# An early-fusion transformer on one core: the waits that hold the scatter of rows into expert groups back to the pace of the shared expert are taken out

## The chip, the cores and the metric

The kernel runs on one core of a Trainium2 chip. The metric is the device time in microseconds (us) of one execution, lower is better. Engines are called by their short names: PE (TensorE), ACT (ScalarE), DVE (VectorE), POOL (GpSimd) and SP (SyncE, which here only issues transfers). Each has its own instruction stream, and they meet only through semaphores that one raises and another waits for.

## The reference, cut to what matters

The model has two layers over 8768 tokens (16 sequences of 548) of 128 features. The change lies in the last block, the feed-forward of layer 1. Cut to its core:

```python
flat = layernorm(x.reshape(S, C))
h_shared = swiglu(flat @ shared_in_w.T)
out_shared = h_shared @ shared_out_w.T + shared_out_b
g_idx = argmax(flat @ group_gate_w.T + group_bias)          # one of 2 groups for each token
e_sel = (flat @ expert_gate_w.T).reshape(S, 2, 4)[token, g_idx] + expert_bias[g_idx]
topv, topi = top_k(softmax(e_sel), 2)                       # 2 of the group's 4 experts
topv = topv / (topv.sum() + 1e-8)
h_expert = swiglu(flat @ expert_in_w.T)
routed = cnt @ expert_out_bias
for e in range(8):
    routed = routed + comb[:, e:e+1] * (h_expert @ expert_out_weight[e].T)
return x + out_shared + routed
```

`comb` holds a token's two weights at its two experts, `cnt` a one there.

## The kernel before

Everything of the last block is in `mix_experts`. Tokens lie as columns in `H` (the residual) and `F` (the normalised tokens), in 69 tiles of 128. It has three parts, which overlap.

**Staging.** For each of 69 tiles, PE transposes `F` (L2638) and ACT copies it to `stage` (`keep_stage`, L2771, 18 groups of up to four tiles); DVE works out for each token its place in a list that has group 0's tokens at the front and group 1's at the back (`route`), and writes its expert weights and its own number behind its 128 features. POOL then sends each tile's 128 rows to their places in `by_group` in device memory, by 69 indirect transfers (L2887), each of which raises `placed` when it has landed. Once all have landed, POOL raises `grouped`.

**The shared expert**, in 23 chunks of three tiles (384 tokens). Each number is split in two parts, so a product takes three matmuls (`split_matmul`, L91 to L93). For chunk c: DVE and ACT split the tokens (`tokens_high` L2776, `tokens_low` L2906), PE makes `mx_a` and `mx_b` (`project`), ACT takes the silu (L2782), DVE multiplies (`hide`, L2912) and both split the result (L2788, L2916); PE turns the counts (L2667, kept by ACT in L2794) and sums the output and the bias in `mx_e` (`finish`, whose last matmul is L2678 and raises `y_done`). DVE adds this to `H` (`add`, L2921), which raises `added`; PE turns the sum back to rows (`turn_rows`, L2685), ACT keeps them (`keep_rows`, L2800, raises `rows_out`), and SP stores them in `out` (L2618). PE's order is written out by hand: `project(c+1, 0)`, `turn_rows(c-1)`, `project(c+1, 1)`, `turn_cnt(c+1)`, `finish(c)`. `turn_rows` waits for `added`, so that PE stands when an `add` is late.

**The group experts.** SP loads the rows of `by_group` in 18 chunks of up to four tiles (L2610); the first four loads stand in its queue behind the store of chunk 19 and a wait for `grouped`. PE turns, projects and multiplies by the four experts of a tile's group; ACT and DVE sum the weighted results (L2832, L2950), and POOL adds each tile's 128 rows to `out` by an indirect transfer that adds (L2897, 70 of them).

The change is in POOL's stream. Before tile 0, 4, 8, ... it waits until the four tiles of that group are in `stage`, and from tile 8 on also for a number of `added`: tile 8 waits for the first `add`, tile 12 for the second, tile 68 for the sixteenth.

Of the kernel before, what the change touches and what calls it, by code (L numbers as in the profile page):

```python
# [2549 lines left out]
def mix_experts(nc, k, x, H, F, GL, high, low, grouped_d, out):  # L2550

    with ExitStack() as st:
# [49 lines left out]
        @block.sync  # L2602
        def _(sp):
            def load(c):
                t, n = CHUNKS2[c]
                if c >= LOADS:
                    t0, n0 = CHUNKS2[c - LOADS]
                    for j in range(t0, t0 + n0):
                        sp.wait_ge(sent[j % RING], 16 * (j // RING) + 16)
                sp.dma_start(tiles[c % LOADS][:, 0:n, :],  # L2610
                             grouped_d[t * P:(t + n) * P, :].rearrange("(t p) d -> p t d", p=P)).then_inc(loaded[c % LOADS], 16)

            sp.dma_start(order[:], x["order"]).then_inc(order_in, 16)
            for c in range(CHUNKS):
                sp.wait_ge(rows_out, c + 1)
                whole = min(CT, (NT - c * CH) // P)
                at = c * CH
                sp.dma_start(out[at:at + whole * P, :].rearrange("(t p) d -> p t d", p=P), rows[c % 2][:, 0:whole, :]).then_inc(stored[c % 2], 16)  # L2618
                rest = min(CH, NT - at) - whole * P
                if rest:  # L2620
                    sp.dma_start(out[at + whole * P:NT, :], rows[c % 2][0:rest, whole, :]).then_inc(stored[c % 2], 16)
                if c == LOAD_AFTER:
                    sp.wait_ge(grouped, 1)
                    for early in range(LOADS):
                        load(early)
            for c in range(LOADS, len(CHUNKS2)):
                load(c)
            for p in range(RING):
                sp.wait_ge(sent[p], 16 * len(range(p, GTILES, RING)))
# [248 lines left out]
        @block.gpsimd  # L2878
        def _(pool):
            pool.wait_ge(placed_at, 1)  # L2880
            pool.wait_ge(combined, 2)
            for t in range(TILES):
                if t % 4 == 0:
                    pool.wait_ge(staged, t // 4 + 1)
                    if t >= 8:
                        pool.wait_ge(added, t // 4 - 1)
                nc.gpsimd.indirect_dma_start(out=grouped_d, out_offset=bass.IndirectOffsetOnAxis(ap=place_i[:, t:t + 1], axis=0),  # L2887
                                             in_=stage[:, t, :], in_offset=None, bounds_check=GTILES * P - 1,
                                             oob_is_err=False).then_inc(placed, 16)
            pool.wait_ge(placed, 16 * TILES)  # L2890
            pool.sem_inc(grouped, 1)
            for p in range(2):
                pool.wait_ge(stored[p], 16 * len(range(p, CHUNKS, 2)) + 16 * (p == (CHUNKS - 1) % 2))
            for j in range(GTILES):
                pool.wait_ge(weighed, j + 1)
                ids = tiles[j // GT % LOADS][:, j % GT, GROW - 1:GROW].bitcast(I32)
                nc.gpsimd.indirect_dma_start(out=out, out_offset=bass.IndirectOffsetOnAxis(ap=ids, axis=0),  # L2897
                                             in_=R[j % RING], in_offset=None, bounds_check=NT - 1, oob_is_err=False,
                                             compute_op=ALU.add).then_inc(sent[j % RING], 16)
# [292 lines left out]
```

## Time and profile before

| | |
|---|---|
| median of 3 runs | 1675.02 us (1675.01 to 1675.83) |
| the profiled execution | 1675.83 us, of which its span from the first to the last instruction is 1674.0 us |
| busy over the span | PE 1299.4 us (78%), DVE 1038.5 (62%), ACT 793.2 (47%), POOL 874.0 (52%) |
| mean granted clock of TensorE | 0.898 |
| L2887, POOL, 69 transfers | 69.5 us busy, 1007 ns each, 69.3 us idle before them |
| L2897, POOL, 70 transfers | 109.0 us busy, 1557 ns each, 84.7 us idle before them |

How to read it: busy shares are means over stages with different limits. In the rows of the trace a line has the start and the length in us, the engine, the line of the kernel, the operation, what it writes and reads, and in brackets how long the engine had stood idle and what ended that. An SPq line is a transfer as SP issues it. The ends of matmuls are modelled from their sizes, their starts are recorded.

### The profile page before, as it was taken

The numbers are of one execution on the slowest core, as the hardware profiler recorded it, in microseconds if no ns is written. First come the engines' busy times: TensorE is split into PE (matmuls) and PEld (weight loads), VectorE is DVE, ScalarE is ACT, GpSimd is POOL, SyncE is SP. The second block draws the span as 40 slices with busy tenths as digits, with TensorE's granted clock in tenths as the row PEclk, the third lists the DMA queues.
The fourth block names the chain that finished last, engine by engine and source line by source line (L and its number), as shares of the span: only waits on it lengthen the run. The fifth ranks groups of instructions, "written<-read, shape, count | busy, mean of one in ns | idle before, by whom it ended". The sixth has DMA issues, their size and how long they took to land. (4 is left out here: it accounts for less than half of the span.)

```text
span 1674.0 us, 27269 instructions
## 1 busy us (share of the span) xinstructions
PE 1299.4 (78%) x8667; PEld 915.8 (55%) x8667; DVE 1038.5 (62%) x1935; ACT 793.2 (47%) x1425; POOL 874.0 (52%) x880
## 2 busy tenths in 40 slices
PE   7689999999854332786645767888898887889997
PEld 5577777777533221665533552333333566677775
DVE  4866666666377782111115798888887465457786
ACT  4244545554434220232213276787786655455443
POOL 2555555555320033788875417777771526615766
PEclk9899999999975565899978788999999989999999
DMA  5160000000001032444446000000000402223443
GB/s 181 61 260 1 0 0 0 0 0 0 1 1 27 1 109 63 85 93 81 83 54 206 15 2 1 2 0 0 0 0 2 156 21 75 81 72 46 57 60 41
DMA packets 84738, 81.05 MB, mean 48 GB/s; under 512 B 18441, under 2 KB 73314, under 8 KB 83258
## 3 DMA queue, kind: packets, MB, share of 16 engines
q1 hardware_dynamic: 57757, 60.24, 11.3%
q0 software_dynamic: 26176, 19.40, 8.5%
q8 instruction: 47, 0.77, 0.2%
q10 hardware_dynamic: 720, 0.32, 0.1%
q14 instruction: 38, 0.31, 0.1%
HBM read 46.36 MB, written 39.64 MB: 51 GB/s over the span
## 5 line engine op out<-in xcount | busy, mean ns | idle before, releaser
L2002 PE MATMUL at_slot<-at_qm,at_ks 128*128 128x512 bf16 (+1 forms) x640 | 161.9, 387 | 39.4 <-DVE at_ks L2149 14.9
L2897 POOL DMA_INDIRECT out_h<-ff_tokens x70 | 109.0, 1557 | 84.7 <-DVE ff_tokens L2950 65.1
L530 PE MATMUL ga_kv<-ga_kern,ga_v 128*128 128x274 f32 x512 | 132.3, 400 | 14.0 <-ACT ga_kern L619 12.4
L2089 ACT ACTIVATE at_clip<-at_slot,at_four 128x1024 bf16<-128x1024 f32 (+1 forms) x96 | 106.9, 1113 | 35.6 <-PE at_slot L2002 33.8
L1472 POOL DMA_INDIRECT moe_sums<-ex_y,slot_sums x69 | 108.4, 1571 | 26.8 <-issue 21.0
L2223 DVE TENSOR_SCALAR at_clip<-at_slot 128x1024 bf16<-128x1024 f32 (+1 forms) x96 | 115.9, 1217 | 2.5 <-PE at_slot L2002 1.6
L530 PEld LDWEIGHTS ga_kv<-ga_kern,ga_v 128*128 128x128 f32 x512 | 92.4, 189 | 37.7 <-ACT ga_kern L619 20.3
L682 POOL TENSOR_TENSOR ga_rot<-ga_by_cos,ga_by_sin 128x274 f32<-128x274 f32 x64 | 48.5, 758 | 113.5 <-DVE ga_by_sin L726 113.4
L611 ACT ACTIVATE ga_rot<-ga_rot 128x274 f32<-128x274 f32 x128 | 55.1, 432 | 109.5 <-POOL ga_rot L682 97.4
L2887 POOL DMA_INDIRECT by_group<-mx_stage,mx_place_i x69 | 69.5, 1007 | 69.3 <-ACT mx_stage L2771 30.5
L2002 PEld LDWEIGHTS at_slot<-at_qm,at_ks 128*128 128x128 bf16 (+1 forms) x640 | 40.5, 97 | 113.9 <-issue 101.1
L2145 POOL TENSOR_SCALAR sa_qkv<-sa_qkv 128x548 f32<-128x548 f32 x48 | 44.9, 936 | 106.4 <-ACT sa_qkv L2101 105.8
L1513 PE MATMUL ex_ps_y<-ex_down,ex_hid 128*128 128x128 f32 (+1 forms) x600 | 89.5, 301 | 14.0 <-ACT ex_hid L1544 13.8
L1562 DVE TENSOR_SCALAR ex_share<-ex_rows,owner_sb 128x1 f32<-128x1 f32 x31 | 6.6, 214 | 148.6 <-PE ex_ps_y L1514 125.2
L1513 PEld LDWEIGHTS ex_ps_y<-ex_down,ex_hid 128*128 128x128 f32 (+1 forms) x600 | 82.6, 208 | 19.2 <-ACT ex_hid L1544 17.9
L1544 ACT ACTIVATE ex_hid<-ex_ps_up,cols_sb 128x274 f32<-128x274 f32 (+1 forms) x96 | 43.4, 489 | 104.5 <-PE ex_ps_up L1500 78.1
L1456 POOL DMA_INDIRECT ex_rows<-token_rows,slot_tokens x69 | 67.4, 976 | 39.4 <-issue 20.7
L2153 POOL TENSOR_SCALAR at_qm<-at_qs,at_headmask 128x548 bf16<-128x548 bf16 x120 | 86.6, 742 | 1.7 <-DVE at_qs L2149 1.7
L1398 POOL DMA_INDIRECT expert_slots<-ct_ids,ct_row x20 | 19.7, 986 | 120.6 <-DVEq L1297 116.0
L2950 DVE SCALAR_TENSOR_TENSOR ff_tokens<-mx_e,ff_tokens 128x128 f32<-128x128 f32 x210 | 72.0, 349 | 15.7 <-ACT ff_tokens L2832 10.7
L2089 ACT ACTIVATE down_b<-at_slot,at_four 128x1024 bf16<-128x1024 f32 (+1 forms) x48 | 53.4, 1113 | 17.7 <-PE at_slot L2002 17.3
L758 DVE TENSOR_TENSOR ga_ukv<-ga_kv,ga_u 128x548 f32<-128x548 f32 x32 | 23.3, 729 | 58.1 <-PE ga_kv L511 58.1
(483 smaller groups left out, 3911.4 us busy)
## 6 DMA issues: line engine op xcount, KB each, us to landing
moe_sums<-ga_zeros SPq DMA_DIRECT2D x8, 1152.0 KB, 13.4
ln_rows<-moe_sums SPq DMA_DIRECT2D x34, 256.0 KB, 3.0
ex_down<-in_down SPq DMA_DIRECT2D x32, 192.0 KB
by_group<-in_blank SPq DMA_DIRECT2D x1, 4655.0 KB
ff_tokens<-by_group SPq DMA_DIRECT2D x17, 266.0 KB, 3.3
token_rows<-ct_rows SPq DMA_DIRECT2D x17, 256.0 KB
out_h<-mx_rows SPq DMA_DIRECT2D x22, 192.0 KB
H<-in_text SPq DMA_DIRECT2D x4, 1024.0 KB, 10.7
```

Of the source, the lines that this page charges most:

```text
L530: last = nc.tensor.matmul(kv[:, e, 0:HALF], v[p][:, mt + 2 * side, e * P:(e + 1) * P], kern[(p + g) % 2][:, side, :], start=mt == 0 and si ...
L611: last = nc.scalar.activation(r[:, side], r[:, side], ACT.Relu)
L1456: nc.gpsimd.indirect_dma_start(out=rows[t % NR][:], out_offset=None, in_=rows_d, in_offset=bass.IndirectOffsetOnAxis(ap=gather_idx[:, t:t ...
L1472: nc.gpsimd.indirect_dma_start(out=sums, out_offset=bass.IndirectOffsetOnAxis(ap=scatter_idx[:, t:t + 1], axis=0), in_=y[t % YR][:], in_of ...
L1513: nc.tensor.matmul(out, hid[e % 2][0:m, f, at:at + P], down[e % 2][0:m, f, :], start=opens and f == 0, stop=False)
L2002: last = nc.tensor.matmul(to[r0:r0 + r, g % 2, :].rearrange("p (s n) -> p s n", s=2), ks[m][:, t * P:t * P + r], qm[m][:, 2 * g:2 * g + 2, ...
L2089: nc.scalar.activation(to[0:r], of[0:r], ACT.Relu, bias=four[0:r], scale=-1.0).then_inc(by_act, 1)
L2153: return eng.tensor_scalar(qm[m][:, h, :], qs[:], headmask[:, h:h + 1], 1.0, ALU.mult, ALU.mult)
L2223: nc.vector.tensor_scalar(to[0:r], of[0:r], 4.0, None, ALU.min).then_inc(by_dve, 1)
L2887: nc.gpsimd.indirect_dma_start(out=grouped_d, out_offset=bass.IndirectOffsetOnAxis(ap=place_i[:, t:t + 1], axis=0), in_=stage[:, t, :], in ...
L2897: nc.gpsimd.indirect_dma_start(out=out, out_offset=bass.IndirectOffsetOnAxis(ap=ids, axis=0), in_=R[j % RING], in_offset=None, bounds_chec ...
L2950: nc.vector.scalar_tensor_tensor(r, part(e), share(e), r, ALU.mult, ALU.add).then_inc(acc if e < 3 else weighed, 1)
```

## The change

It takes two lines out of POOL's stream. The waits for `staged`, the order of the transfers and all that the other engines do stay as they are.

```diff
             for t in range(TILES):
                 if t % 4 == 0:
                     pool.wait_ge(staged, t // 4 + 1)
-                    if t >= 8:
-                        pool.wait_ge(added, t // 4 - 1)
                 nc.gpsimd.indirect_dma_start(out=grouped_d, out_offset=bass.IndirectOffsetOnAxis(ap=place_i[:, t:t + 1], axis=0),
                                              in_=stage[:, t, :], in_offset=None, bounds_check=GTILES * P - 1,
                                              oob_is_err=False).then_inc(placed, 16)
```

## Rows read from the trace of the kernel before

**Rows 1.** The page's first line: the profiled execution.

```profile
span 1674.0 us, 27269 instructions
```

**Rows 2.** Busy time, instructions, granted clock, DMA share and GB/s by stretch.

```profile
1376.70:1478.30 101.60, 81.66 (x421) 67.34 (x422) 51.45 (x97) 51.35 (x114) 62.11 (x62) 0.93 0.24 73
1478.30:1497.20 18.90, 18.66 (x106) 15.30 (x105) 12.78 (x26) 12.39 (x28) 0.00 (x0) 1.00 0.14 43
1502.00:1650.00 148.00, 146.82 (x661) 116.59 (x662) 115.90 (x271) 70.80 (x148) 93.21 (x60) 1.00 0.40 54
```

The columns of Rows 2 are the stretch in us from the span's start, its length, then busy us and number of instructions of PE, of PE's weight loads, of DVE, of ACT and of POOL, and TensorE's granted clock as a share of 2.4 GHz.

**Rows 3.** Eight of POOL's 69 scatters (L2887) in order of time.

```profile
1367.19 1.12 POOL L2887 DMA_INDIRECT by_group<-mx_stage,mx_place_i  x1 [30.53 <-ACT mx_stage L2771]
...
1376.35 0.97 POOL L2887 DMA_INDIRECT by_group<-mx_stage,mx_place_i  x1 [0.30 <-issue]
...
1381.99 0.97 POOL L2887 DMA_INDIRECT by_group<-mx_stage,mx_place_i  x1 [0.30 <-issue]
1387.08 0.97 POOL L2887 DMA_INDIRECT by_group<-mx_stage,mx_place_i  x1 [4.11 <-DVE H L2921]
...
1413.75 0.97 POOL L2887 DMA_INDIRECT by_group<-mx_stage,mx_place_i  x1 [0.30 <-issue]
1417.61 1.00 POOL L2887 DMA_INDIRECT by_group<-mx_stage,mx_place_i  x1 [2.88 <-DVE H L2921]
...
1462.87 0.97 POOL L2887 DMA_INDIRECT by_group<-mx_stage,mx_place_i  x1 [0.30 <-issue]
...
1474.44 0.97 POOL L2887 DMA_INDIRECT by_group<-mx_stage,mx_place_i  x1 [0.45 <-issue]
```

**Rows 4.** POOL's waits from 1366 to 1500 us: total, times, longest.

```profile
POOL by_group L2887 <- DVE H L2921: 14.8, 4, 5.0
```

**Rows 5.** Ten of DVE's 23 adds (L2921), one for each chunk, in order of time.

```profile
1376.73 0.56 DVE L2921 TENSOR_TENSOR H<-H,mx_e 128x384 f32<-128x384 f32 x1 [0.40 <-issue]
...
1385.69 0.55 DVE L2921 TENSOR_TENSOR H<-H,mx_e 128x384 f32<-128x384 f32 x1
...
1408.54 0.55 DVE L2921 TENSOR_TENSOR H<-H,mx_e 128x384 f32<-128x384 f32 x1
...
1416.21 0.55 DVE L2921 TENSOR_TENSOR H<-H,mx_e 128x384 f32<-128x384 f32 x1 [3.14 <-remote]
...
1439.05 0.55 DVE L2921 TENSOR_TENSOR H<-H,mx_e 128x384 f32<-128x384 f32 x1
...
1446.68 0.55 DVE L2921 TENSOR_TENSOR H<-H,mx_e 128x384 f32<-128x384 f32 x1 [3.10 <-remote]
...
1457.64 0.55 DVE L2921 TENSOR_TENSOR H<-H,mx_e 128x384 f32<-128x384 f32 x1
...
1467.46 0.55 DVE L2921 TENSOR_TENSOR H<-H,mx_e 128x384 f32<-128x384 f32 x1
...
1478.25 0.55 DVE L2921 TENSOR_TENSOR H<-H,mx_e 128x384 f32<-128x384 f32 x1
...
1497.19 0.55 DVE L2921 TENSOR_TENSOR H<-H,mx_e 128x384 f32<-128x384 f32 x1
```

**Rows 6.** Matmuls that raise a semaphore, and ACT instructions that wait for one.

```profile
1412.34 0.33 PE L2678 MATMUL mx_e<-mx_cnt_turned,ff_out_bias_low 9*128 9x384 f32 x1
...
1442.86 0.33 PE L2678 MATMUL mx_e<-mx_cnt_turned,ff_out_bias_low 9*128 9x384 f32 x1
...
1462.70 0.34 PE L93 MATMUL mx_b<-mx_f,ff_shared_in_low 128*128 128x384 f32 x1
...
1465.32 0.49 ACT L2782 ACTIVATE mx_silu<-mx_a 128x384 f32<-128x384 f32 x1 [2.98 <-remote]
...
1482.05 0.33 PE L2678 MATMUL mx_e<-mx_cnt_turned,ff_out_bias_low 9*128 9x384 f32 x1
...
1482.48 0.48 ACT L2794 ACTIVATE mx_cnt_turned<-mx_t 9x384 fp32r<-9x384 f32 x1 [0.16 <-PE mx_e L2678]
```

**Rows 7.** SP's first loads of the grouped rows (four together).

```profile
1495.93 2.48 SPq L2610 DMA_DIRECT2D ff_tokens<-by_group  x4
```

## The prediction, made before the changed kernel was run

> **What bounds the kernel now.** I began with the page's totals [rows 1] and went to the only stage that the change touches, the 23 chunks of the shared expert, which run beside POOL's scatter. Three views carry the argument. The busy times by stretch [rows 2] compare the chunk loop beside the scatter with the same loop just behind it. The reader is to see that PE is busy 81.66 of 101.60 us in the first and 18.66 of 18.90 in the second, where POOL does nothing. The adds in order of time [rows 5] give the loop's pace: sixteen chunks from 1376.73 to 1478.25, which is 6.35 us a chunk, and then four from 1478.25 to 1497.19, which is 4.74. So the loop loses 101.5 - 16 x 4.74 = 25.7 us while the scatter runs. The chain of waits that ends last runs through this loop without a break, so each microsecond lost or won there is one of the kernel. POOL's own rows [rows 3] show the scatter: 69 transfers, the first at 1367.19, the last over at 1475.41.
>
> What the loop loses its time to is seen where one engine answers another. Behind the scatter the last matmul of `finish` ends at 1482.05 + 0.33 = 1482.38 and ACT's next instruction that needs it starts at 1482.48, 0.1 us later [rows 6]. Beside the scatter the same matmul ends at 1412.67 and DVE's add starts at 1416.21, after 3.1 us of idling; and again 1443.19 and 1446.68 [rows 5, 6]. The matmul that releases the silu ends at 1463.04, the silu starts at 1465.32 [rows 6]. What PE has done is known to the others up to 3.5 us late, PE then runs out of work before `turn_rows`, and the chunk takes 7.6 to 9.8 us. Answers of ACT and DVE show no such delay. I call this a jam. I do not know its mechanism; it is there only while POOL scatters.
>
> **The change part by part.** It removes sixteen waits for `added` from POOL's stream (before tiles 8, 12, ... to 68) and adds nothing.
>
> First, what POOL gains. Four of the waits hold it for 14.8 us in all, the longest 5.0 [rows 4]. The others hold it for a fraction of a microsecond or not at all. Tiles 0 to 7, which have no such wait, start 9.16 us apart from the first to the last [rows 3], so a step without it is 1.31 us. 68 steps from 1367.19 make the last one start at 1456.2 and end at 1457.2, and now it ends at 1475.4: the scatter is over 18.2 us sooner. This by itself is worth nothing. Its end is waited for by SP's first loads alone, and these start at 1495.93, 20.5 us after the last transfer was issued, because they stand behind the store of chunk 19 [rows 7]. The cover is that store, which goes with the chunk loop. It would take a loop more than 20 us faster, and a scatter that had not moved, for the end of the scatter to matter. What POOL does next (L2897) waits for work of the last part, at 1515, so nothing queued behind the removed waits is short of time.
>
> `stage` is all written at 1367, since POOL's first transfer waits for its last ACT copy [rows 3], so the waits for `staged` that stay hold nothing.
>
> Second, what the loop loses or wins, which decides. Of the old 101.5 us the scatter will fill 80.5 (1376.7 to 1457.2), more densely. If a chunk takes T in it, the loss is 80.5 x (1 - 4.74 / T), against 25.7 now. No row shows the loop beside a scatter without pauses for so long, so T has to be bounded:
>
> - Nothing lost beside the scatter (T = 4.74): -25.7 us. Against it stands every chunk of the old stretch.
> - The pace stays what it is on the average, T = 6.35: loss 20.5, so -5.2 us.
> - Each of the transfers costs what it costs now, however dense: 25.7 / 62 is 0.41 us for each of the 62 in the stretch [rows 2], and the sum is 0.
> - The pace of the chunks in which a jam met a POOL that had run without pause: 1408.54 to 1416.21 and 1439.05 to 1446.68, mean T = 7.65 [rows 5]: loss 30.6, so +4.9 us.
> - The pace of the two longest, 1376.73 to 1385.69 and 1457.64 to 1467.46, mean T = 9.39: loss 39.9, so +14.2 us.
>
> I take T = 7.65. The reason is where the jams end. POOL's transfer of 1413.75 is issued by 1414.72, POOL then waits for `added`, and DVE gets its answer at 1416.21, 1.49 us later; the transfer of 1462.87 is issued by 1463.84, POOL waits, and ACT gets its answer at 1465.32, 1.48 us later [rows 3, 5, 6]. So in each a jam ends about the same short time after POOL has gone quiet, and POOL goes quiet because the jam keeps `added` back. The removed waits are thus a brake: the loop's own lateness stops what makes it late. Without them a jam must clear beside a running POOL. It can do so: the four chunks from 1416.21 to 1439.05, with a pause only at their start, take 5.7 us each [rows 5]. So I do not take the longest.
>
> The Trainium skill speaks against this ("SBUF — State Buffer", section "SBUF: two separate sides"): it says that the ports of the engines and those of the transfers are disjoint, so that neither can slow the other, and that PE and ACT never wait for anyone. By that rule a denser scatter would do no harm. The trace does not agree for this stage: 6.35 us a chunk beside the scatter, 4.74 behind it [rows 5], with PE's answers late [rows 6]. It agrees for the last part, where POOL is busy 93.21 of 148 us with transfers and PE still 146.82 [rows 2].
>
> The sum: +4.9 us in the loop, 0 at the scatter's end, 0 in the last part. The profiled execution has a span of 1674.0 and a time of 1675.83, so its own forecast is a span of about 1678.9 and a time of 1680.7. The median of the runs is 0.8 us lower, at 1675.02, and I forecast against it: 1680.0 us.
>
> **The rivals.**
>
> 1. No change that can be measured. The price is one for each transfer and not for their crowding: the same 69 are issued, they cost the same 25.7 us, only earlier. For it speaks that the step between transfers inside a run is the same 1.3 us before and after, so that only the pauses go; against it, that the pace just behind a pause is better than that before the next. It gives 1675.0.
> 2. Faster, because the loop is slowed by the time that the scatter runs, at the rate of now. The scatter is 18.2 us shorter, and the loop runs at 4.74 sooner: -5.2 us, 1669.8. It decides if T stays under 6.96 (where the loss in 80.5 us is 25.7). For it: the mean pace includes the pauses' own stalls, which would go. Against it: the pauses stand at the end of jams, not at their start.
> 3. Much faster: the jams are made by the pauses, by the restart of POOL and by PE's clock, which is at 0.93 in the stretch and at 1.00 behind it [rows 2]. Between the loss of nothing (-25.7) and rival 2; with T = 5.6, which the chunk behind the pause at 1467.46 comes near (two chunks from there to 1478.25 take 5.4 each [rows 5]), it is 80.5 x 0.154 = 12.4 lost, -13.3 us, 1661.7. The last part speaks for it, since POOL's transfers do not hurt PE there [rows 2]; but those are fewer for the time, 60 in 148 us against 62 in 101.6.
> 4. Slower still: jams clear only when POOL is quiet. T = 9.39 gives +14.2 us, 1689.2, and a loop that stands until the scatter ends would lose more.
>
> **How the numbers follow.** I call 0.2% (3.4 us) what a measurement of this kernel can tell from no change. My forecast (about 1680.0) has 0.32, rival 4 0.10, rival 1 0.30, rival 2 0.18, rival 3 0.10. Slower is 0.32 + 0.10 = 0.42, no change 0.30, faster 0.28. The chances of both signs are large, so the range goes from rival 2 to rival 4: 1668 to 1690, which leaves rival 3 and the worst of rival 4 out. The likeliest case's own range is 1678.5 to 1685.
>
> **What would show it.** Right: the last L2887 ends near 1457; POOL has no wait for DVE in it; SP's first loads still stand behind the store of chunk 19; the adds come 7 to 8 us apart until the scatter ends and 4.7 behind it; waits of DVE and ACT for late answers of PE sum to more than now; everything from 1502 on is the old course moved later by 5 us. Wrong: adds at 6 us or less beside the scatter (rivals 2 and 3), or as many microseconds lost as before in a shorter time (rival 1). The weakest step is the pace that I took for a loop beside a POOL without pauses, since only two chunks carry it, and both ended in a pause.

## The result, and the profile after

The change makes the kernel slower by 3%: 1728.86 us (median of 4 runs, 1727.73 to 1729.5) against 1675.42 in the same session, ratio 1.0305 with a 95% interval of 1.0285 to 1.0325. The sign was forecast, the size was not: 1680.0 was the forecast, and the range ended at 1690. In `mix_experts` all lines behind the edit are two lower: L2887 is L2885 now, L2921 is L2919.

First the busy times by stretch of the changed kernel, with the columns of [rows 2]: the chunk loop beside the scatter, just behind it, later, and the last part.

```profile
1377.00:1457.10 80.10, 17.84 (x74) 15.16 (x75) 7.82 (x14) 7.61 (x16) 61.20 (x63) 0.58 0.18 58
1468.10:1474.90 6.80, 6.25 (x21) 5.16 (x22) 3.11 (x8) 2.51 (x6) 0.00 (x0) 0.52 0.09 29
1480.20:1499.10 18.90, 18.67 (x105) 15.31 (x104) 12.78 (x25) 12.52 (x29) 0.00 (x0) 1.00 0.14 43
1556.00:1704.00 148.00, 146.15 (x657) 115.77 (x658) 115.50 (x270) 70.63 (x148) 92.93 (x60) 1.00 0.40 55
```

Beside the scatter PE is busy 17.84 of 80.10 us. In [rows 2] it was 81.66 of 101.60. The third row and the last part are those of before. The row just behind the scatter is not: PE is busy 6.25 of 6.80 us there, but at a granted clock of 0.52, close to the lower of its two levels (1.2 GHz). PE had issued nothing for 48 us not long before, with the clock at 0.50:

```profile
1404.00:1452.00 48.00, 0.00 (x0) 0.00 (x0) 1.11 (x2) 1.50 (x3) 36.72 (x38) 0.50 0.18 58
```

The first and last of POOL's 69 scatters and its waits in this stretch:

```profile
1368.44 1.12 POOL L2885 DMA_INDIRECT by_group<-mx_stage,mx_place_i  x1 [27.80 <-ACT mx_stage L2771]
...
1456.16 0.97 POOL L2885 DMA_INDIRECT by_group<-mx_stage,mx_place_i  x1 [0.30 <-issue]
```

```profile
POOL by_group L2885 <- ACT mx_stage L2771: 27.8, 1, 27.8
POOL by_group L2885 <- issue: 20.7, 68, 0.3
```

POOL does what was forecast: no wait for DVE, and it is done at 1457.1 in place of 1475.4. The adds stand beside those of [rows 5]:

```profile
1377.02 0.56 DVE L2919 TENSOR_TENSOR H<-H,mx_e 128x384 f32<-128x384 f32 x1 [0.28 <-PE mx_e L2678]
...
1391.22 0.56 DVE L2919 TENSOR_TENSOR H<-H,mx_e 128x384 f32<-128x384 f32 x1 [4.84 <-remote]
...
1452.19 0.55 DVE L2919 TENSOR_TENSOR H<-H,mx_e 128x384 f32<-128x384 f32 x1 [27.88 <-remote]
...
1468.05 0.55 DVE L2919 TENSOR_TENSOR H<-H,mx_e 128x384 f32<-128x384 f32 x1
...
1499.14 0.55 DVE L2919 TENSOR_TENSOR H<-H,mx_e 128x384 f32<-128x384 f32 x1
```

Two chunks get done in the 75 us from 1377.02 to 1452.19. From 1377.02 to 1499.14 there are nine; at 4.74 us each they would take 42.7 us, they take 122.1, and so 79.4 are lost where the old loop lost 25.7. The difference is 53.7 us. The first add is 0.3 us later than before (1377.02 against 1376.73) and the last one 54.1 (1558.77 against 1504.65); the spans differ by 54.8. Of the 79.4 us, 65.7 are lost in the first two chunks and 11.1 in the third (1452.19 to 1468.05, 15.9 us long). The next takes 6.84 us with PE busy nearly all the time, at the lower clock of the row above, and the one behind it 5.31 us; that is 2.7 us more.

What the adds wait for is PE's word. The view is the timeline of PE and ACT:

```profile
1396.97 0.33 PE L2678 MATMUL mx_e<-mx_cnt_turned,ff_out_bias_low 9*128 9x384 f32 x1
...
1401.92 0.52 PE L93 MATMUL mx_b<-mx_f,ff_shared_in_low 128*128 128x384 f32 x1
...
1452.80 0.90 PE L2685 MATMUL mx_t<-ident_sb,H 128*128 128x128 f32 x3 [50.35 <-issue]
```

```profile
1405.29 0.49 ACT L2800 ACTIVATE mx_rows<-mx_t 128x384 f32<-128x384 f32 x1 [4.70 <-remote]
1422.09 0.49 ACT L2782 ACTIVATE mx_silu<-mx_a 128x384 f32<-128x384 f32 x1 [16.31 <-remote]
...
1452.25 0.48 ACT L2794 ACTIVATE mx_cnt_turned<-mx_t 9x384 fp32r<-9x384 f32 x1 [28.52 <-remote]
...
1463.39 0.49 ACT L2782 ACTIVATE mx_silu<-mx_a 128x384 f32<-128x384 f32 x1 [10.25 <-remote]
```

The third chunk's last matmul ends at 1397.30. The add that waits for it starts at 1452.19, 54.9 us later. The projection behind it ends at 1402.44 (the row of 1401.92), and its silu starts at 1463.39, 61.0 us later. PE itself has issued all that it may by 1402.4 and stands for 50 us at `turn_rows`, which waits for that add. What it has finished becomes known in the order in which it finished it, one piece at a time: the rows of chunk 1 at 1405.29, a projection at 1422.09, the third chunk's sum at 1452.2 and the next projection at 1463.39. In the kernel before, the latest word for which an engine stood came 5.5 us after its matmul: the silu of 1465.32 in [rows 6] is that of this projection, and not of the matmul of 1462.70 as the prediction has it.

```profile
1459.51 0.34 PE L93 MATMUL mx_b<-mx_f,ff_shared_in_low 128*128 128x384 f32 x1
```

In the changed kernel the chain of waits shows the same pieces, none of which belongs to work of an engine:

```profile
1401.20 21.41 issue
1423.72 28.44 another core or an unknown queue
1453.14 10.22 another core or an unknown queue
```

SP's first loads, to be set beside [rows 7], are 53.9 us later. They still stand behind the store of chunk 19, and the scatter has long ended:

```profile
1549.83 2.77 SPq L2610 DMA_DIRECT2D ff_tokens<-by_group  x4
```

### The profile page after: what moved, and what is told of

Its sections match the earlier page's. It is cut to its first block and busy times, and to the rows that moved or that the text cites. A ratio compares the mean times of both kernels' runs of the same rounds, so it can differ in the third digit from the quotient of the medians.

```text
span 1728.8 us, 27253 instructions
## 1 busy us (share of the span) xinstructions
PE 1310.2 (76%) x8667; PEld 925.3 (54%) x8667; DVE 1039.7 (60%) x1935; ACT 792.7 (46%) x1425; POOL 871.9 (50%) x880
## 3 DMA queue, kind: packets, MB, share of 16 engines
q0 software_dynamic: 26176, 19.40, 8.2%
## 5 line engine op out<-in xcount | busy, mean ns | idle before, releaser
L1513 PE MATMUL ex_ps_y<-ex_down,ex_hid 128*128 128x128 f32 (+1 forms) x600 | 95.0, 313 | 15.6 <-ACT ex_hid L1544 14.3
L2002 PEld LDWEIGHTS at_slot<-at_qm,at_ks 128*128 128x128 bf16 (+1 forms) x640 | 40.5, 97 | 114.0 <-issue 101.4
L1513 PEld LDWEIGHTS ex_ps_y<-ex_down,ex_hid 128*128 128x128 f32 (+1 forms) x600 | 87.3, 218 | 21.8 <-ACT ex_hid L1544 19.1
L2885 POOL DMA_INDIRECT by_group<-mx_stage,mx_place_i x69 | 68.0, 985 | 48.5 <-ACT mx_stage L2771 27.8
L2089 ACT ACTIVATE down_b<-at_slot,at_four 128x1024 bf16<-128x1024 f32 (+1 forms) x48 | 53.4, 1113 | 17.8 <-PE at_slot L2002 17.3
L2685 PE MATMUL mx_t<-ident_sb,H 128*128 128x128 f32 x66 | 12.7, 305 | 62.1 <-issue 59.4
```

The costliest lines, as they stand in the source:

```text
L1513: nc.tensor.matmul(out, hid[e % 2][0:m, f, at:at + P], down[e % 2][0:m, f, :], start=opens and f == 0, stop=False)
L2002: last = nc.tensor.matmul(to[r0:r0 + r, g % 2, :].rearrange("p (s n) -> p s n", s=2), ks[m][:, t * P:t * P + r], qm[m][:, 2 * g:2 * g + 2, ...
L2089: nc.scalar.activation(to[0:r], of[0:r], ACT.Relu, bias=four[0:r], scale=-1.0).then_inc(by_act, 1)
```

## The experiments

Three questions were open: what ends a jam, what in the scatter makes it, and whether a better brake than the old one exists. All edits are in POOL's loop over the tiles. "Before" on these chips is 1677.5 to 1678.6 us (medians of each call), with single runs from 1671.0 to 1683.6, so single times are read with some 5 us of care and the adds are read first. The scatter also starts at different times in the traces, from 1362.9 to 1368.7, so its length tells more than its end.

**Pauses of other kinds.**

```diff
                     if t >= 8:
-                        pool.wait_ge(added, t // 4 - 1)
+                        pool.wait_ge(placed, 16 * t)            # own_pause
```

> The waits for the adds are replaced: from tile 8 on POOL waits, before each fourth tile, until all its own earlier scatters have landed. The chunk loop has no part in this brake. Theory A (late semaphores of TensorE are let through when POOL's stream of transfers goes quiet, whatever made it quiet): sixteen pauses of 1 to 2 us are enough, no standing of tens of microseconds, time within 1665 to 1685 us. Theory B (only the loop's own progress can brake it, since a pause must last until the jam is over): short pauses do not clear jams, the loop stands for long again, 1700 us or more.

1672.48 us, ratio 0.9959 [0.9945, 0.9974]. The loop takes no part in this brake, and its loss is gone. Busy by stretch, POOL's waits, and SP:

```profile
1377.00:1457.00 80.00, 78.64 (x438) 64.47 (x438) 53.78 (x102) 53.03 (x119) 45.58 (x44) 1.00 0.26 80
```

```profile
POOL by_group L2887 <- DMA by_group<-mx_stage,mx_place_i: 37.2, 16, 3.8
```

```profile
1488.42 2.02 SPq L2610 DMA_DIRECT2D ff_tokens<-by_group  x4
```

PE is busy 78.64 of 80 us, and the adds from 1378.5 to 1473.2 come 4.7 us apart. Sixteen pauses of 2 us each keep the jams away. The gain is mostly not cashed: the scatter now ends at 1487 and the loads wait for `grouped` until 1488.42, so that the last add comes 22.9 us after the one before it (2.8 in the changed kernel). The time is in theory A's range, and theory B's (1700 us or more) falls. But no long jam ever forms here, so this run shows that short pauses prevent jams, not that they end one. own_every_16 below settles that.

`one_in_four` keeps the old wait for `added` before tiles 8, 24, 40 and 56 alone:

> Of the sixteen waits for the adds only four are kept, before tiles 8, 24, 40 and 56. Theory A (a jam ends soon after POOL goes quiet, and one that begins lasts until then): each of the four ends one jam, the loop stands up to 16 steps of 1.31 us (21 us) between them, 1685 to 1715 us. Theory C (the number of pauses does not matter, a single one prevents the standing): 1675 us like before.

1707.15 us, ratio 1.0167 [1.0144, 1.019]. This is in theory A's range; theory C falls. Adds are up to 25.6 us apart, and at three of the kept waits the scatters are 21, 11 and 14 us apart. There PE's late word comes 3.4, 2.4 and 2.6 us after POOL's last transfer was issued. The jam clears each time and comes again.

`by_projected` waits before each tile from 4 on for `projected` of number `t // 2 + 1`:

> POOL's waits are tied more closely to the loop: before each tile from 4 on it waits for the projection number t//2 + 1 that TensorE has finished, so that a single late semaphore of TensorE stops POOL within two tiles instead of within a few. Theory A: jams are ended sooner than before, the loop loses 10 to 20 us beside the scatter in place of 25.7: 1660 to 1672 us. Theory B (the loss of before is a price of each transfer, not of jams): 1675 us as before, within 0.2%.

1672.83 us, ratio 0.9961 [0.9946, 0.9976], a little above the range of theory A. The adds beside the scatter are still 4.4 to 9.8 us apart, 6.3 on the average, and fifteen chunks lose 22.7 us where theory A had 10 to 20: a brake that follows the delay acts when the delay is there. `both` has the old waits, and own landings awaited before each eighth tile:

> The waits for the adds of the kernel before, and besides the wait for its own landings before each eighth tile. If both brakes act on the same jams, the loop is not better than in own_every_8 (adds at 5.6 us on the average, 1670 us); if a jam that own_every_8 lets begin is cut short by the wait for the adds, they come at 5.0 to 5.4 us and the time is 1660 to 1668 us.

1665.78 us, ratio 0.9923 [0.9901, 0.9944], adds 5.5 us apart on the average. The eighth-tile waits alone gave 0.9953 [0.9936, 0.9971] (own_every_8 below). The two intervals overlap, so whether the brakes add up is not shown.

**How long a run may be.** The wait for its own landings before each fifth, sixth, eighth and sixteenth tile:

```diff
+                if t >= 8 and t % 6 == 2:                       # own_every_6
+                    pool.wait_ge(placed, 16 * t)
```

> As own_pause, but POOL waits for its own landings only before each eighth tile. In own_pause the adds came 4.7 us apart beside the whole scatter, but its sixteen pauses of 1.85 us over the step of 1.28 made the scatter end at 1488, and the loads of the last part waited 22 us for it. Eight pauses should end it near 1467, when the loop is at its twentieth chunk. Theory A (the jam builds up over some ten transfers and a short quiet clears it): adds 4.7 us apart, no wait for the loads, 1648 to 1655 us. Theory F (runs of eight are too long, jams begin in them): adds at 5 to 6 us, 1655 to 1675 us.

> The same with runs of sixteen transfers. Theory A: a jam begins near the tenth transfer of a run (in the kernel before, delays began 7 to 11 us after each restart) and ends with the run: the loop loses some 8 us in each of four runs, 1665 to 1690 us. If runs of sixteen stay clean, the number of transfers is not what fills up, and the time is below 1655 us.

> POOL waits for its own landings before each fifth tile from 8 on. By rate the runs so far order as follows: 2.1 us a transfer (spaced) and 1.8 (own_pause) leave the adds 4.7 us apart, 1.54 (own_every_8) 5.6, 1.4 (own_every_16) and 1.28 (the changed kernel) stand. Here a transfer comes each (5 x 1.28 + 1.85) / 5 = 1.65 us and the scatter ends near 1476. Theory G (the mean rate of indirect transfers decides, with a limit between 1.54 and 1.8): adds at 4.7 to 5.0 us, loads wait some 8 us, 1652 to 1662 us. Theory K (the length of a run decides): runs of five are already too long for some chunks, adds at 5.2 us or more, 1660 to 1675 us.

> The same before each sixth tile: 1.59 us a transfer, the scatter ends near 1471. Theory G: adds at 4.7 to 5.3 us, 1650 to 1665 us. Theory K: between own_every_5 and own_every_8, adds at 5.3 us or more, 1662 to 1675 us.

| run | adds beside the scatter, from the second on | scatter ends (its length) | us | ratio |
|---|---|---|---|---|
| own_pause (4) | 4.7 us apart | 1487.1 (124.2) | 1672.48 | 0.9959 |
| own_every_5 | 4.7 | 1479.9 (116.8) | 1664.42 | 0.9927 [0.991, 0.9943] |
| own_every_6 | 5.1 | 1479.4 (114.0) | 1658.27 | 0.9882 [0.9865, 0.9898] |
| own_every_8 | 5.8, up to 8.3 | 1476.0 (107.3) | 1670.56 | 0.9953 [0.9936, 0.9971] |
| own_every_16 | up to 28.5 | 1464.0 (96.7) | 1715.78, one run | |

So both sides of the bargain are seen: few pauses leave jams, many pauses move the scatter's end past the loop. own_every_16 misses its expectation (1665 to 1690). Its four pauses are of the same kind as those of own_pause, yet they do not end the jams:

```profile
1409.91 0.97 POOL L2887 DMA_INDIRECT by_group<-mx_stage,mx_place_i  x1 [0.30 <-issue]
1413.03 0.97 POOL L2887 DMA_INDIRECT by_group<-mx_stage,mx_place_i  x1 [2.15 <-DMA by_group<-mx_stage,mx_place_i]
```

POOL is quiet for 2.15 us here. The projection that ended at 1401.96 is known at 1413.55, with POOL at work again, and the sum that ended at 1415.79 only at 1430.61. So theory A is right for short delays only: once a jam is long, a short pause does not clear it, and the quiet must last, as it did in one_in_four. The kernel with runs of eight starts its jams inside a run and never gets long ones. Theory F, not A, described it. Runs of five have the adds of theory G and, since some pauses took up to 2.6 us over the step and not 1.85, the time of theory K; runs of six have the adds and the time of theory G.

**What in the transfers does it.** Each of these is the changed kernel but for one thing. None of them groups the rows, so their outputs are not the kernel's; the loop beside the scatter is what they are read for.

```diff
-                nc.gpsimd.indirect_dma_start(out=grouped_d, out_offset=bass.IndirectOffsetOnAxis(ap=place_i[:, t:t + 1], axis=0),
-                                             in_=stage[:, t, :], in_offset=None, bounds_check=GTILES * P - 1,
...
+                nc.gpsimd.dma_start(grouped_d[t * P:(t + 1) * P, :], stage[:, t, :]).then_inc(placed, 16)     # pool_direct
...
+                nc.gpsimd.indirect_dma_start(out=narrow_d, out_offset=bass.IndirectOffsetOnAxis(ap=place_i[:, t:t + 1], axis=0),
+                                             in_=stage[:, t, 0:16], in_offset=None, bounds_check=GTILES * P - 1,   # narrow
...
+                nc.gpsimd.indirect_dma_start(out=grouped_d, out_offset=bass.IndirectOffsetOnAxis(ap=stage[:, t, GROW - 1:GROW].bitcast(I32), axis=0),   # ordered
```

> Without the waits, and each of the 69 indirect scatters is a direct transfer of the same 128 rows from POOL's queue, to consecutive rows of the same tensor; the order of the rows is left out. Theory D (the indirect descriptors, with their reads of the places, hold the semaphores up): no jam, adds 4.7 to 5.5 us apart, time near 1650 us. Theory E (any stream of transfers that POOL issues back to back does it): the loop stands as in the changed kernel, about as long as the stream runs.

> The changed kernel, but each scattered row is 16 numbers instead of 133, into a tensor of its own; the rows of the last part are left out, so only the loop beside the scatter is to be compared. Theory I (the bytes moved hold the semaphores up): no jam, adds 4.7 us apart. Theory J (the making of 128 indirect descriptors for each transfer holds them up, whatever they move): the loop stands for tens of microseconds as in the changed kernel.

> The changed kernel, with indirect transfers whose places are the tokens' own numbers, so that the rows land in device memory one after the other as in pool_direct; the grouping is left out. Theory L (scattered addresses in device memory make the transfers hold the semaphores up): no jam, adds 4.7 us apart. Theory J (the indirect transfer's own work in POOL, wherever the rows go): the loop stands for tens of microseconds as in the changed kernel.

pool_direct: 1648.86 us (one run). POOL issues the same bytes more than twice as fast, and PE loses nothing, neither in the 24.8 us in which the stream still runs (first row) nor over the whole stretch:

```profile
1377.00:1401.80 24.80, 24.41 (x138) 20.02 (x137) 16.68 (x32) 16.57 (x38) 24.77 (x47) 1.00 0.55 168
1377.00:1457.00 80.00, 78.83 (x440) 64.63 (x439) 54.04 (x102) 53.20 (x119) 24.77 (x47) 1.00 0.28 84
...
1367.92 2.12 POOL L2885 DMA_DIRECT2D by_group<-mx_stage  x4
```

Four transfers in 2.12 us is 0.53 us each, and each raises `placed` by 16 as the indirect ones do. Over the whole execution both kernels move 26176 packets in the queue `software_dynamic`, which is POOL's. So neither the bytes nor the number of packets or of completion signals holds PE's back. narrow: 1724.43 us (one run), an eighth of the bytes, and the loop stands all the same:

```profile
1372.31 0.56 DVE L2921 TENSOR_TENSOR H<-H,mx_e 128x384 f32<-128x384 f32 x1 [0.40 <-PE mx_e L2678]
...
1410.38 0.55 DVE L2921 TENSOR_TENSOR H<-H,mx_e 128x384 f32<-128x384 f32 x1 [23.73 <-remote]
...
1460.93 0.56 DVE L2921 TENSOR_TENSOR H<-H,mx_e 128x384 f32<-128x384 f32 x1 [6.95 <-remote]
```

ordered: 1727.08 us (one run), two chunks from 1374.6 to 1451.0: the addresses are not it. Theories D and J hold, E, I and L fall: it is something that only the indirect transfer does. What part of it is not shown.

**Rate, or running dry.** Here a fill of a scratch tile stands behind each scatter. In `spaced` POOL waits for the fill (256 columns); in `spaced_small` the fill has four columns and nothing waits for it; in the `even_` kernels POOL waits only for the fill before, long done. Nothing waits for a landing.

```diff
                                              oob_is_err=False).then_inc(placed, 16)
+                if t > 0:
+                    pool.wait_ge(spaced, t)
+                nc.gpsimd.memset(spacer[:], 0.0).then_inc(spaced, 1)                       # even_short: 256 columns
```

> The changed kernel, but POOL clears a scratch tile of 256 columns after each scatter and waits for that, so that the transfers come further apart (an estimate: 1.8 to 2.2 us instead of 1.28) and POOL never waits for a landing. Theory G (the rate of indirect transfers decides): no jam, adds 4.7 us apart, and the time is set by the scatter's end, 1650 to 1690 us. Theory H (the stream must be let run dry): the loop stands as in the changed kernel, 1720 us or more.

> The changed kernel, with a small fill of four columns of a scratch tile behind each scatter and no wait at all: the transfers come apart evenly by the step of 1.28 us and the fill (an estimate: 0.2 to 0.4 us), and never run dry. Theory G: if the step comes out at 1.6 us or more, adds 4.7 to 5.3 us apart and 1650 to 1665 us; at 1.5 us or less the loop is held like in own_every_8 or worse. Theory H (the stream must be let run dry from time to time): the loop stands, 1700 us or more, at either step.

> The changed kernel, with a fill of a 128 x 256 scratch tile behind each scatter, which took 0.33 us in the run spaced, and a wait only for the fill before, long done. The transfers should come evenly, 1.5 to 1.7 us apart (an estimate from 0.97 + 0.33 and the 0.3 between). Theory G (the mean rate decides, limit between 1.54 and 1.65): adds at 4.7 to 6 us, the scatter ends near 1475, 1652 to 1675 us. Theory H (the queue must run dry, as it does behind the waits for landings): long standing, 1700 us or more.

> The same with twice as many columns in the fill: 1.8 to 2.1 us a transfer. Theory G: adds 4.7 us apart and the time set by the scatter's end, 1670 to 1690 us. Theory H: a transfer lands 1.1 to 2.2 us after its start, so that the queue runs dry here on most steps; clean too. If it is not clean, a pause behind which nothing is outstanding is what counts.

> As even_short with a fill of 128 columns: a step of 1.3 to 1.36 us. If delay builds up only when transfers come faster than some limit and drains when they come slower, the loss here is somewhere between the changed kernel's (53 us) and none, 1665 to 1720 us; if any break in the stream is enough, adds at 4.7 us and 1650 us.

> As even_short with a fill of 192 columns: a step of 1.36 to 1.42 us. Limit above it: adds at 5 to 7 us, 1655 to 1690 us. Limit below it: adds at 4.7 us, the scatter ends before the loop needs it, 1646 to 1652 us.

| run | step: median, mean | adds beside the scatter, from the second on | us |
|---|---|---|---|
| the kernel before | 1.28, 1.58 | up to 9.8 us apart | 1675.42 |
| the changed kernel | 1.28, 1.29 | up to 61.0 | 1728.86 |
| spaced_small | 1.28, 1.36 | up to 42.8 | 1729.18, ratio 1.0305 [1.0288, 1.0323] |
| even_128 | 1.36, 1.40 | up to 35.1 | 1717.02, one run |
| even_192 | 1.41, 1.43 | up to 15.7 | 1696.34, one run |
| even_short | 1.46, 1.56 | 4.7 | 1654.01, ratio 0.9854 [0.9832, 0.9876] |
| even_long | 1.68, 1.74 | 4.7 | 1666.25, one run |
| spaced | 2.07, 2.10 | 4.7 | 1687.87, one run |

The fill of spaced_small fitted into the 0.3 us between two scatters and left the usual step at 1.28 us. So it tells the rate and the running dry not apart, but it shows that a fill by itself is no remedy. The others form a curve: the longest gap shrinks from 61.0 us to 15.7 as the usual step goes from 1.28 to 1.41 us, and the loss is gone at 1.46. From there on only the later end of the scatter costs. even_192 (1696.34 us, expected at most 1690) and even_long (1666.25, expected at least 1670) lie outside their expected times; their adds say which theory fits. These rows of even_192 and even_short differ by 0.06 us in the fill and by 29 us of PE's time:

```profile
1426.32 0.97 POOL L2887 DMA_INDIRECT by_group<-mx_stage,mx_place_i  x1 [0.17 <-issue]
1427.29 0.27 POOL L2892 MEMSET mx_spacer<- 128x192 f32 x1
1427.73 0.97 POOL L2887 DMA_INDIRECT by_group<-mx_stage,mx_place_i  x1 [0.16 <-issue]
...
1377.00:1457.00 80.00, 50.49 (x233) 41.52 (x231) 27.43 (x51) 27.07 (x59) 70.77 (x113) 0.81 0.22 71
```

```profile
1421.92 0.97 POOL L2887 DMA_INDIRECT by_group<-mx_stage,mx_place_i  x1 [0.16 <-issue]
1422.89 0.33 POOL L2892 MEMSET mx_spacer<- 128x256 f32 x1
1423.38 0.97 POOL L2887 DMA_INDIRECT by_group<-mx_stage,mx_place_i  x1 [0.17 <-issue]
...
1377.00:1457.00 80.00, 79.49 (x440) 64.59 (x439) 53.98 (x103) 53.11 (x119) 71.59 (x103) 1.00 0.28 85
...
1471.56 2.02 SPq L2610 DMA_DIRECT2D ff_tokens<-by_group  x4
```

Theory G, the rate, holds. The limit, which I had put between 1.54 and 1.65 us, is lower, but it is bounded less sharply than by the usual steps alone: seventeen of even_short's 68 steps took 1.7 to 1.85 us, so by the means it lies between 1.43 and 1.56. Nor is the mean over the whole scatter what counts. The kernel before has a mean step of 1.58 us and own_every_8 has 1.56, as even_short does, and they lose 1.6 and 1.0 us a chunk: their streams come at 1.28 us in runs of eight or more, and not evenly. Theory H, that the stream must be let run dry by waits for landings, falls. In even_long the updates of `placed` come some 2.2 us after the start of their transfer, with the next one started at 1.68, so that even there the stream does not run dry (the expectation had 1.1 to 2.2 us).

even_short is the version that beats both kernels: 1654.01 us, 1.5% under the kernel before and 4.3% under the changed one (1654.01 / 1728.86 = 0.957, medians of different sessions). Its scatter is as long as that of the kernel before (107.2 us against 108.2); it ends at 1470.3, and SP's first loads are issued at 1471.56. pool_direct, where nothing holds the loop or the loads, has them at 1468.91 and takes 1648.86 in its one run, so by that run some 5 us are left in this stage.

## Why the prediction was wrong, point by point

- **The loop beside the scatter is what counts, and PE's late word is its loss.** Right: nearly all of the difference lies between 1377 and 1480, and in the runs with clean answers of PE the loop runs at 4.7 us a chunk.
- **POOL's gain (end at 1457.2, 18.2 us sooner) is worth nothing by itself.** Right: 1457.1, and the loads go with the chunk loop.
- **The removed waits are a brake.** Right in kind: with fewer of them (one_in_four) or none the loop stands. But the reason given, that a jam ends some 1.5 us after POOL goes quiet, rests on two rows. In the changed kernel late words still arrive 8.4 us after POOL's last transfer, and in own_every_16 a quiet of 2.15 us did not end a jam. And no quiet is needed to prevent one: even_short has none, only a lower and even rate.
- **The step that failed is the pace, T = 7.65, and in it the sentence that a jam can clear beside a running POOL.** The sum had a loss of 30.6 us in the loop; 79.4 were lost. Two chunks took 75.2 us, T = 37.6 in place of 7.65. The evidence for it was that four chunks from 1416.21 to 1439.05 took 5.7 us each "with a pause only at their start". POOL's rows of the kernel before, which the prediction passes over as waits of a fraction of a microsecond, say otherwise:

```profile
1429.06 1.00 POOL L2887 DMA_INDIRECT by_group<-mx_stage,mx_place_i  x1 [1.03 <-issue]
...
1435.28 0.97 POOL L2887 DMA_INDIRECT by_group<-mx_stage,mx_place_i  x1 [1.08 <-issue]
```

  Both stand before a tile that waits for `added`, and each took 0.7 to 0.8 us more than the 0.30 of the others. With them no run at the full rate beside those four chunks is longer than eight transfers. The longest of the old trace is twelve (1448.07 to 1462.87, two steps 0.2 us longer), and the longest chunk, 9.8 us, lies at its end. own_every_8 and own_every_16 show what the length of a run does: adds up to 8.3 us apart with runs of eight, up to 28.5 with runs of sixteen. So no chunk of the old trace had met a full-rate stream of sixteen transfers or more, and T = 7.65 was the pace of a loop that was braked. The bounds taken from such rows could only be lower bounds.
- **The size of the delay was misread as well.** The prediction has PE's word up to 3.5 us late, and takes the matmul of 1462.70 for the one that releases the silu of 1465.32. The semaphores are counted up in order, and this silu needs the projection before it, which ended at 1459.85: 5.5 us. That was the jam of the longest chunk (1457.64 to 1467.46), which the prediction set aside.
- **Rival 4** named the right course ("a loop that stands until the scatter ends would lose more") but was priced at T = 9.39, from chunks ended by the brake, and given 0.10. A loop that stands for the 80.5 us would have lost 80.5 - 25.7 = +54.8; +53.4 was measured. That the two agree so well is in part luck: two chunks did get done beside the scatter, and the third with its late words and the two chunks behind it cost 13.8 us more. This bound belonged in the sum, and the range should have reached to it.
- **Rivals 1 to 3** fall. The price of a transfer is not fixed (rival 1): the same 69 cost 79.4 us at a step of 1.28 and nothing at 1.46. Rivals 2 and 3 had the loop faster, and it is slower.
- **The rule that a denser scatter does no harm.** The Trainium skill ("SBUF — State Buffer", "SBUF: two separate sides") has it that a transfer cannot be slowed by an engine's work, or the other way round. pool_direct agrees with it: with a stream of more than twice the rate PE is busy 24.41 of 24.80 us. For the indirect scatter it does not carry to the loop's time, PE being busy 17.84 of 80.10 us, and the measurement decides. What is late there is the word that a matmul is done. The matmuls themselves are not slowed: one of 384 columns takes 0.34 us at the full clock, beside the scatter (1381.94) and behind it (1475.24), and 0.52 at the lower one, beside it (1453.82) and behind it (1469.67). So the traces say nothing against the rule where it speaks of ports.

## What to carry to other kernels

Where a wait is triggered by the lateness that it cures, the trace shows the cured system only: no row of it bounds what happens without the wait, so price the case in which the stalled loop does not move until the other stream has ended, and let the range hold it. Look for a brake's small engagements as well as its long ones. And when a stream of indirect transfers runs beside matmuls whose results others await, compare the time from a matmul's end to its waiter's start with and without the stream. Match the two by counting the semaphore's updates, and not by taking the last matmul ahead of the waiter, which makes a delay look short. If it grows, a few tenths of a microsecond between the transfers may be worth more than any feedback, as they were here.

## What the runs showed of the hardware that I had not expected

POOL's indirect transfers of 128 rows, issued each 1.28 us, hold back the semaphore updates of TensorE by up to 61.0 us, and they then arrive in order. ACT's and DVE's arrive at once meanwhile: the silu of 1422.09 ends at 1422.58 and DVE's product starts at 1422.61; the add of 1452.19 ends at 1452.74 and PE's `turn_rows` starts at 1452.80. With an even stream (usual step 1.46 us, mean 1.56) no add, silu or kept row starts more than 1.3 us after its matmul, and none does beside direct transfers at 0.53 us. In the changed kernel the delay outlasts the last transfer: POOL had issued it by 1457.13, and the last word for which ACT stood idle came at 1465.53, 8.4 us later. In the kernel before, two answers came 1.5 us after POOL went quiet.

In which unit the updates are held is not settled: the runs exclude the bytes, the packets, the addresses and the number of completion signals, and leave what POOL does for an indirect transfer. Whether matmuls that raise no semaphore are delayed too was not tried.

One rival stands untested. Each execution on record, the timed ones too, carries a span and a granted clock, so it seems that each ran under the hardware profiler, and the profiler's own records suffer from the same stream. The 69 transfers raise `placed` 1104 times. The kept traces hold 165 records of these updates for the changed kernel, 377 for the kernel before, 510 for even_short, 948 for spaced, and all 1104 for pool_direct. So the indirect stream makes records of semaphores go missing, and most of all where PE's updates are latest. Whether the two share a path, and how much of the delay would be there with the profiler off, is open. The comparisons between the kernels hold as they were measured.
